# ScalarE copies the turned context tiles and scales Wq in VectorE's place

## The edit

ScalarE copies the 13 turned context tiles; VectorE still copies the 16 turned token tiles. The copies on ScalarE count on a semaphore of their own (ctxT_ready), and TensorE waits on one or the other. In each round ScalarE's copy of the next tile stands ahead of its other work, and the first copy ahead of the loop. ScalarE also multiplies Wq by the norm's channel weights, in round 12 (s == KT - 1), where VectorE did so in round 11.

```diff
@@ -254,7 +254,7 @@
         turned, turnT_ready, projected, squared, v_kept, norm_ready, scale_ready, unit_ready = (
             sem(n) for n in ("turned", "turnT_ready", "projected", "squared", "v_kept", "norm_ready",
                              "scale_ready", "unit_ready"))
-        ctx_doubled = sem("ctx_doubled")
+        ctx_doubled, ctxT_ready = sem("ctx_doubled"), sem("ctxT_ready")
         unit_turned, high_kept, low_kept = (sem(n) for n in ("unit_turned", "high_kept", "low_kept"))
         x_stats, x_rstd, x_factor, x3_ready = (sem(n) for n in ("x_stats", "x_rstd", "x_factor", "x3_ready"))
 
@@ -562,6 +562,19 @@
                     act.activation(v[:, n, :], v_projection, ACT.Copy).then_inc(v_kept, 1)
                 act.activation(squares[n % 2], projection(n), ACT.Square).then_inc(squared, 1)
 
+            def copy_turned(n):
+                act.wait_ge(turned, n + 1)
+                if n >= 2:
+                    act.wait_ge(projected, n - 1)
+                act.activation(turnedT[n % 2], bank[n % 2][:, 0:C], ACT.Copy).then_inc(ctxT_ready, 1)
+
+            def scale_wq():
+                act.wait_ge(in_wq, 16)
+                act.wait_ge(in_gnorm, 16)
+                for c in range(CH):
+                    last = act.activation(wq[:, c, :], wq[:, c, :], ACT.Copy, scale=gnorm_t[:, c:c + 1])
+                last.then_inc(wq_scaled, 1)
+
             def high_half(n):
                 act.wait_ge(unit_turned, n + 1)
                 if n == 0:
@@ -620,7 +633,12 @@
                 if k == 41:
                     gate_exps(blk)
 
+            copy_turned(0)
             for s in range(NU + 4):
+                if s + 1 < KT:
+                    copy_turned(s + 1)
+                if s == KT - 1:
+                    scale_wq()
                 if s >= 4:
                     high_half(s - 4)
                 if 0 <= s - (KT - 2) < NT:
@@ -703,8 +721,10 @@
                 else:
                     pe.wait_ge(x3_ready, n - KT + 1)
                     src = x3[(n - KT) % 3]
-                if n >= 2:
-                    pe.wait_ge(turnT_ready, n - 1)
+                if 2 <= n < KT + 2:
+                    pe.wait_ge(ctxT_ready, n - 1)
+                elif n >= 2:
+                    pe.wait_ge(turnT_ready, n - KT - 1)
                 for c in range(CH):
                     last = pe.transpose(bank[b][:, c * P:(c + 1) * P], src[:, c * P:(c + 1) * P], ident[:, :])
                 last.then_inc(turned, 1)
@@ -712,7 +732,7 @@
 
             def project(n):
                 b = n % 2
-                pe.wait_ge(turnT_ready, n + 1)
+                pe.wait_ge(*((ctxT_ready, n + 1) if n < KT else (turnT_ready, n - KT + 1)))
                 if 3 <= n < KT + 3:
                     pe.wait_ge(unit_ready, n - 2)
                 if n < KT:
@@ -1062,12 +1082,6 @@
                 dve.tensor_scalar(key_bias[:, :], key_bias[:, :], shift[:, 0:1], None, ALU.subtract
                                   ).then_inc(key_bias_ready, 1)
 
-            def scale_wq():
-                dve.wait_ge(in_wq, 16)
-                dve.wait_ge(in_gnorm, 16)
-                for c in range(CH):
-                    last = dve.tensor_scalar(wq[:, c, :], wq[:, c, :], gnorm_t[:, c:c + 1], None, ALU.mult)
-                last.then_inc(wq_scaled, 1)
 
 
 
@@ -1121,7 +1135,6 @@
                 ins.then_inc(low_kept, 1)
 
             dve.wait_ge(s_const, 1)
-            copy_turned(0)
 
             dve.wait_ge(in_qs, 16)
             dve.wait_ge(in_ks, 16)
@@ -1133,7 +1146,7 @@
                               scale_qk[:, :].unsqueeze(1).to_broadcast([P, 2, D]), scale_inv[:, 0:1], None, ALU.mult
                               ).then_inc(scales_ready, 1)
             for s in range(NU + 4):
-                if s + 1 < NU:
+                if KT <= s + 1 < NU:
                     copy_turned(s + 1)
                 if 1 <= s <= NU:
                     sum_squares(s - 1)
@@ -1150,8 +1163,6 @@
                         token_stats(t)
                 if s == STATS_STEPS:
                     token_variances()
-                if s == STATS_STEPS + 2:
-                    scale_wq()
                 if s == STATS_STEPS + 1:
                     dve.wait_ge(x_rstd, 1)
                     link(dve.tensor_tensor(st_f[:, :], st_w[:, :], st_r[:, :], ALU.mult))
```

## The computation

```python
x = stable_layernorm(layernorm(x), g_norm)      # (2048, 256)
q = x @ Wq                                      # 8 heads x 64
k, v = split(context @ Wkv, 2)                  # context (1601, 192)
k, v = null key and value put in front
q = l2norm(q) * q_scale
k = l2norm(k) * k_scale
out = softmax(8 * q @ k.T) @ v
x = x + tanh(g_xattn) * stable_layernorm(out @ Wo, g_out)
x = x + tanh(g_ffn) * top1_expert_ffn(layernorm(x))   # 8 experts, hidden 512
```

## The kernel as it stood

| | before |
|---|---|
| median of 3 runs | 638.92 us (638.32 to 641.29) |
| profiled execution | 639.62 us, its span 637.8 us |
| TensorE (PE) busy | 593.0 us, 93% |
| VectorE (DVE) busy | 460.5 us, 72% |
| ScalarE (ACT) busy | 359.3 us, 56% |
| GpSimd (POOL) busy | 155.4 us, 24% |
| VectorE's copies of turned tiles (L1095) | 29, mean 423 ns |
| VectorE's scaling of Wq (L1069) | 2, mean 482 ns |
| key tiles projected (first L723 to last, start) | 9.6 to 56.5 us |

### Profiler output for the unedited kernel

One profiled execution on the slowest core, in us unless ns is written; L12 is line 12 of the kernel. 1 busy time (PEld: TensorE's weight loads), 2 busy tenths in 40 slices (PEclk: granted clock), 3 DMA queues, 4 the chain that ended last, 5 costly groups with the idle time before them and its releaser, 6 DMA issues.

```text
span 637.8 us, 10469 instructions
## 1 busy us (share of the span) xinstructions
PE 593.0 (93%) x3358; PEld 279.2 (44%) x3359; DVE 460.5 (72%) x707; ACT 359.3 (56%) x477; POOL 155.4 (24%) x187
## 2 busy tenths in 40 slices
PE   6999998999999999999999999999999554999996
PEld 3444553333323422432522342442233332999995
DVE  2897997787989588889779869868878852233332
ACT  1355667676665477666386757556865011565662
POOL 2757872000000071021052102016102012122222
PEclk9999999999999999999999999999999966799999
DMA  8500000000000000004000004000004996233330
GB/s 261 211 1 17 2 1 1 17 7 12 17 16 1 18 2 16 17 35 181 0 16 16 0 16 149 0 0 0 0 0 158 361 347 242 70 104 94 86 88 22
DMA packets 25494, 41.51 MB, mean 65 GB/s; under 512 B 3093, under 2 KB 11510, under 8 KB 25336
## 3 DMA queue, kind: packets, MB, share of 16 engines
q1 hardware_dynamic: 21422, 33.81, 16.2%
q0 software_dynamic: 2384, 6.31, 2.7%
q10 hardware_dynamic: 1658, 1.02, 0.6%
HBM read 20.89 MB, written 18.02 MB: 61 GB/s over the span
## 4 chain that ended last, share of the span: by engine, by line
PE 69%; DVE 15%; POOL 6%; issue 5%; ACT 2%; DMA 2%; DVEq 0%; POOLq 0%; SPq 0%; ACTq 0%
PE bank L794 22%; PE pairbank L780 17%; PE bank L981 7%; PE pairbank L990 6%; PE bank L812 3%; DVE region L1176 3%; DVE region L1181 3%; POOL region L504 3%; PE pairbank L738 2%; PE pairbank L739 2%; POOL rows L507 2%; ACT region L586 2%; PE bank L805 1%; PE bank L751 1%; PE bank L834 1%
## 5 line engine op out<-in xcount | busy, mean ns | idle before, releaser
L586 ACT ACTIVATE region<-pairbank,key_bias,sim_scale 128x1024 f32<-128x1024 f32 (+1 forms) x208 | 241.8, 1202 | 139.3 <-PE pairbank L780 123.4
L1176 DVE TENSOR_TENSOR region<-region 128x1024 f32<-128x1024 f32 (+1 forms) x176 | 219.9, 1249 | 34.2 <-ACT region L586 28.1
L794 PE MATMUL bank<-region,v 128*64 128x512 f32 (+1 forms) x832 | 201.9, 605 | 1.5 <-ACT region L586 1.4
L780 PE MATMUL pairbank<-q_now,kT 64*128 64x512 f16 (+1 forms) x1248 | 154.8, 378 | 4.9 <-ACT region L586 4.5
L780 PEld LDWEIGHTS pairbank<-q_now,kT 64*128 64x128 f16 (+1 forms) x1248 | 51.9, 95 | 126.7 <-ACT region L586 60.5
L794 PEld LDWEIGHTS bank<-region,v 128*64 128x64 f32 (+1 forms) x832 | 50.3, 136 | 105.0 <-issue 99.6
L500 POOL TENSOR_TENSOR st_w<-st_w,minus_half 128x4 f32<-128x4 f32 x4 | 4.1, 1033 | 204.9 <-DVE st_w L1216 204.9
L1181 DVE RECIPROCAL region<-bank 128x512 f32<-128x512 f32 x15 | 50.3, 3351 | 0.0
L981 PE MATMUL bank<-region 128*128 128x128 f32 x368 | 48.4, 288 | 1.2 <-DVE region L1398 0.6
L481 POOL TENSOR_TENSOR inv_norm<-norm_sq,minus_half 128x8 f32<-128x8 f32 x29 | 48.6, 1675 | 2.4
L981 PEld LDWEIGHTS bank<-region 128*128 128x128 f32 x368 | 47.8, 204 | 3.0 <-issue 1.9
(11 more groups left out here) (209 smaller groups left out, 632.9 us busy)
## 6 DMA issues: line engine op xcount, KB each, us to landing
tokens_by_expert<-empty_rows SPq DMA_DIRECT2D x8, 1285.0 KB, 16.5
region<-tokens_by_expert SPq DMA_DIRECT2D x23, 257.0 KB, 2.7
q_now<-q_later SPq DMA_DIRECT2D x12, 256.0 KB, 2.3
rows<-in_x SPq DMA_DIRECT2D x4, 512.0 KB, 10.2
w_first<-in_L_ffn_W SPq DMA_DIRECT2D x1, 2048.0 KB, 14.5
q_later<-in_L_ffn_W SPq DMA_DIRECT2D x1, 2048.0 KB, 7.5
kT<-in_L_ffn_W SPq DMA_DIRECT2D x2, 1024.0 KB, 14.7
q_later<-in_L_ffn_W SPq DMA_DIRECT2D x1, 1024.0 KB, 4.9
```

Source lines behind the costliest of these rows:

```text
L586: act.activation(probs[k % NP][0:r, :], pairbank[k % 2][0:r, :], ACT.Exp, bias=key_bias[0:r, kt:kt + 1], scale=sim_scale[0:r, :]).then_inc ...
L780: last = pe.matmul(pairbank[k % 2][0:r, i * QB:(i + 1) * QB], kT[channels, pair, of_key, kt * P:kt * P + r], q_now[channels, 2 * pair + of ...
L794: last = pe.matmul(bank[pair % 2][i * D:(i + 1) * D, :], v[0:r, kt, h * D:(h + 1) * D], probs[k % NP][0:r, i * QB:(i + 1) * QB], start=(kt ...
L1176: dve.tensor_tensor(acc[0:r, :], acc[0:r, :], probs[k % NP][0:r, :], ALU.add).then_inc(psum_added, 1)
```

## Forecast, written ahead of the run

The prediction took TensorE to be the bound while keys are projected. It summed +1.8 us for the late start and -0.35 us for one wait to about +1.4 us, or 640.3 us, with a range of 638.6 to 641.8.

## On the chip

The edit hardly moved the run time (+0.48%).

The change made the kernel slower by about half a per cent: 642.18 us in the median (640.25 to 645.43, 8 runs) against 639.81 us of the kernel before in the same runs (637.30 to 641.55), a ratio of 1.0048 with a 95% interval of 1.0028 to 1.0068. That is 3.1 us (1.8 to 4.4), where +1.4 us was forecast; the forecast range ended at 641.8 us. The ratio is not that of the two medians, which lie 2.4 us apart, within its interval. The profiled execution took 641.39 us, its span 639.6 us.

The account below looks back on a forecast made before the run.

Parts of the forecast that it names:

- steady rounds gain nothing: Key projection rounds of 3.60 us: taking a 0.42 us copy from VectorE saves nothing, because TensorE does not wait for it.
- one wait gives back 0.35 us: TensorE's 1.19 us wait for VectorE at 24.92 us: moving the copy just ahead gives back about 0.35 us.
- The wait on GpSimd's power: The 0.84 us wait at 55.18 us: it hangs on GpSimd's 2.93 us power, which starts no earlier.
- the scaling of Wq costs nothing on either engine: Scaling of Wq, 2 times 0.48 us on VectorE: ends well ahead of the first query on either engine, counted as nothing.
- the term of 1.8 us for the late start: Kernel start: first projection waits for ScalarE's copy behind its table load, starting near 11.4 us, 1.8 us later, never recovered.

## Looking back

### Why the kernel came out 3.1 us slower, and the forecast said 1.4

**The main cause is the first of the 13 copies, and it alone.** ScalarE first issues its 14 DMAs, until 9.08 us with the change, and loads its function table, until 10.39; VectorE made this copy at 6.85 us. With the change, but with that one copy back on VectorE, the kernel takes 637.82 us against 637.58 before, ratio 0.9999 (0.9979 to 1.0019); the change has 1.0048 (1.0028 to 1.0068). With that one copy alone on ScalarE and everything else as before the ratio is 1.0032 (1.0008 to 1.0055).

**The forecast that steady rounds gain nothing was right.** TensorE is busy for 3.60 of 3.60 us in a key round before and after, while VectorE's work fell to 3.13.

**The forecast that one wait gives back 0.35 us was right.** TensorE waited 1.19 us for VectorE at 24.92 us before its projection; the same wait became 0.86, and over the stage 0.34 us came back (3.12 us late at the first copy of V, 2.78 at the first score matmul). The wait on GpSimd's power, which was forecast to stay as it was, grew from 0.84 to 1.16 us, because TensorE came to it earlier by the 0.28 us of a wait that vanished ahead of it.

**The forecast that the scaling of Wq costs nothing on either engine was right.** On ScalarE it took 1.33 us, at 57.01 us, and the first query projection did not wait.

**The step that failed is the term of 1.8 us for the late start.** It had the first projection start 1.8 us late, behind ScalarE's DMAs and table load, and nothing more lost. The place was right, but the term put what the matmuls lose after the wait at nothing. In the profiled execution the start is 1.35 us late (10.93, not 9.58), and 1.77 us more are matmuls at half rate: the four of the first projection's first half took 3.68 us up to the next group, not 2.26, and that group 1.41, not 1.06. Together 3.12 us. The spacing shows the half rate, 0.85 us between two weight loads where 0.43 stood before: the levels of 1.2 and of 2.4 GHz. The trace's own clock records agree. The first of them is a rise to full clock, at 10.34 us before and at 15.36 us with the change; the profile's column gives 1.00 for all that lies ahead of that first record, so it does not show the low stretch.

**The baseline took a part too.** The forecast added its 1.4 us to 638.92 us, the median of three runs; in the eight runs beside the change the kernel before had 639.81. So by the medians 0.9 us of the distance between 640.3 and 642.18 us is not the change's.

What TensorE did before it rose: in the kernel before it worked without a break from 6.05 us and rose at 10.34 us. With the change it worked from 6.15 to 9.8 us, stood still for 1.13 us before it had risen, and was still low at 12.77 us; it rose at 15.36 us. Without its 6 filler matmuls, the dummy products that keep TensorE busy ahead of the first projection, the kernel before, with nothing moved, also had the first four at 3.66 us, after 1.68 us of idling, and rose at 12.23 us. And the change with 9 fillers had risen at 9.16 us, before the copy came: after 1.51 us of idling the four took 1.96 us. So the idle time hurt because it fell ahead of the rise. The Trainium skill, "TensorE: Matmul & The Clock Gate", section "What's actually happening", has the array start at 1.2 GHz and activity release it to 2.4. The trace agrees: ahead of the rise four of these matmuls take 3.75 us, behind it 1.96.

**The time of ScalarE's first copy is itself loose.** Over the eight profiled executions the table load began between 9.07 and 10.16 us, as ScalarE's DMA issues took longer or shorter. Before, ScalarE had nothing to do until 13.0 us and this did not matter; with the change the first projection waits for it, and in the trace with this one copy alone moved, where the load began at 10.16, it started at 11.99 us. The 1.8 us of the forecast took the table load at 9.66 us, where the profiled execution of the change had it at 9.11, so the usual wait may well be longer than the 1.35 us of that one trace; this is argued and was not timed. The load itself is 1.28 us in each trace. The Trainium skill, "ScalarE: Activation LUTs", section "What ACT_TABLE_LOAD costs", puts the load at about 1283 ns, as here, and a drain of about 1380 ns beside it; at this first load no such drain shows, as the copy starts at 10.40 us, right behind the load's end at 10.39.

**A second loss stands in the attention, where the forecast had nothing.** In the trace of the change the granted clock falls near 350 us, to 0.67 from 350 to 355 us, and six score matmuls take 1.42 us where they took 0.82. From the first score matmul to the last it is 394.5 us against 393.2 before, so that the last one is 4.1 us late (494.8, not 490.7) after a first one 2.78 late. The trace with only the first copy moved has the same fall (0.71 from 350 to 355 us, 394.7 us of scores); the six others have none, with 392.9 to 393.2 us, though TensorE waits some 0.94 and 0.44 us there in all eight. Whether the late start brings it about was not tested.

**What stays open** is how the timed 3.1 us divide among the wait, the half rate and that fall. Fillers that removed the half rate from the traces brought the start of the scores from 2.78 us late to 1.42 (9 fillers) and 0.91 (14), yet the times stayed at 3.3 us (1.8 to 4.8) and 2.7 us (1.6 to 3.9) over before. Part of that is a price of the fillers' kernels themselves: what the device time holds beyond the span from first to last instruction is 1.72 to 1.85 us in every execution with 6 fillers or none, and 1.85 to 2.91 us in those with 9 and 14, for a reason that no run shows. By the mean span the change with 14 fillers is 2.2 us over before (638.2 against 636.0) and with 9 fillers 2.7 us (638.9 against 636.1). The rest cannot be told from the scatter at the end: from the last score matmul to the end of the span it takes 143.9 to 145.0 us in four of the eight traces and 147.1 to 147.8 in the other four, whatever was changed; before is among the long ones and the change among the short. So one trace's total tells little, and in the kernel before, fillers that delayed the scores by 1.56 us cost 1.3 us (0.3 to 2.4), which says only that a late start is not multiplied by much further on.

### What to carry to other kernels

Before work goes to an engine because it has idle time on average, look at the moment of its first use: here ScalarE, busy for only 56% of the span, was bound by DMA issues and a table load until 10.39 us. Keep what gates the first matmul on the engine that is ready first, and move only the repeats. When TensorE is made to wait near the start, add to the wait what its matmuls will lose at the lower clock, and read the spacing of its instructions, since the clock column did not show it here. Follow the delay to the end of the kernel too: here 1.3 us more were lost 350 us in.

### What the runs showed of the hardware that was not expected

- The clock column gives 1.00 for the time ahead of the trace's first clock record, the rise at 15.36 us with the change and at 10.34 before, over matmuls that ran at half pace: 512 columns took 1061 ns each, and weight loads stood 0.85 us apart, with the change; 592 ns and 0.43 us at the full rate before.
- An idle stretch of 1.13 us before TensorE had reached the higher level left the next four matmuls at half rate (3.75 us); one of 1.51 us after it had reached it did not (1.96 us). Where TensorE worked without a break it rose between 8.81 and 10.56 us.
- The end of ScalarE's DMA issues moved by 1.1 us between executions (table loads at 9.07 to 10.16 us), though its list of transfers is the same in all kernels.
- After waits of some 0.94 and 0.44 us in the attention, alike in all eight traces, the granted clock fell in two of them, to 0.67 and 0.71 from 350 to 355 us, and in six it did not.
